# Gated cross attention and mixture-of-experts block: expert weights loaded in four groups on the SP queue, one normalisation moved ahead, five closing sums on TensorE

## The chip, the cores and the metric

The kernel runs on one core of a Trainium2 chip. The metric is device time in microseconds (us), as the median of three runs. PE is TensorE, PEld its weight loads, DVE is VectorE, ACT is ScalarE, POOL is GpSimd, SP is SyncE; a q behind a name (SPq, ACTq, POOLq) is that engine's queue of issued DMAs.

## The reference

```python
x = x + tanh(g_xattn) * cross_attention(layernorm(x), ctx, ctx, gamma)      # 16 batches x 128 rows x 256
x = x + tanh(g_ffn)   * block(layernorm(x), ...)

def block(hidden):                                   # E=32 experts, K=4 of them per row, I=128
    xn = rmsnorm(hidden) ; q, k, v = xn@wq, xn@wk, xn@wv     # 16 query heads, 4 key heads, D=128
    q, k = rotate(q), rotate(k)
    x  = hidden + softmax(causal(q @ k.T / sqrt(D))) @ v @ wo
    xf = rmsnorm(x)
    probs = softmax(xf @ gate_w.T) ; sel = top_k(probs + bias, 4) ; rw = probs[sel] / sum
    moe = sum over the 4 selected e of rw_e * ((silu(xf@weg[e]) * (xf@weu[e])) @ wed[e])
    return x + moe + (silu(xf@wsg) * (xf@wsu)) @ wsd          # the shared expert
```

All values are float32.

## The kernel before

The program is written by hand for each engine; semaphores alone order the engines, and each engine and each DMA queue keeps its written order. It has four stages.

1. Cross attention, batch by batch, in the first quarter of the span.
2. Self attention (`body(b, u)` in the functions `ffn_tensor`, `ffn_scalar`, `ffn_vector` and `ffn_gpsimd`, L1167 and on). `body(b)` works on the heads of batch b and, between them, on the projections of batch b+1 and the routing of batch b-1. DVE makes the normalised rows `zr` of a batch (`dve_norm_rows`, L420), PE transposes them (L262), ACT scales the transpose into `h_t` (L358), PE projects (L288), DVE multiplies by the rotation tables (`dve_rotate`, L435), POOL adds the two products into `k_t` or `q_t` (L549), PE forms the scores (L302), DVE takes row maxima (L446), ACT the exponentials (L387), DVE reciprocals (L453). POOL scatters each row with its weight into the lists `x_rows` of its experts in HBM (L574). Routed rows of 14 batches are stored in `xt_dram` and read back into `wq_sb` (L1138, L1139) for the shared expert (L611, L620).
3. The experts' tiles. 96 tiles of 128 rows: SP loads tile s from `x_rows` into one of eight slots of `wkv_sb` (L1145), PE transposes it (L1276), DVE scales (L1520), PE multiplies by the gate and up weights (L1284), ACT and DVE form the hidden values, PE transposes them (L1295) and multiplies by the down weights (L1301), ACT scales the result (L1385), POOL scatters it into `y_rows` in HBM (L1603). The load of tile s waits until the store of tile s-8 has landed. Tile s uses an expert whose number is at most s.
4. The closing sums. SP gathers the four results of each row, batch by batch, 16 loads of 512 KB (L1162); DVE adds them for eleven batches (L1548, L1551, L1554), POOL for batches 1, 4, 7, 10 and 13 (L1616, L1619, L1622); ACT issues the stores of the output in the order of the batches (L1403).

All experts' gate and up weights stand in one SBUF tensor `gu`. Its second half (`EARLY` = 16 experts and up) serves during self attention as space for `k_t`, `q_t` and `o_t`, each of `k_t` and `q_t` in two copies u = 0 and 1, for even and odd batches. Experts 0 to 15 are therefore loaded early, at 245, by SP, and experts 16 to 31 by ACT's queue behind its wait for the last attention output:

```python
act.wait_ge(fs["y"], NB)
load_expert_weights(act, EARLY, E, wsem2)     # L188 gate, L189 up: 2 MB each
```

In `ffn_vector`, batch 1's `dve_norm_rows` stands behind the five rotations of batch 0. In `ffn_tensor`, `body(0)` transposes batch 1's rows right behind the first scores.

## Time and profile before

| what | us |
| --- | --- |
| median of 3 runs | 966.94 (966.46 to 967.31) |
| the profiled execution, its own time | 968.9 |
| its span | 966.7 |
| cross attention | about 0 to 245 |
| self attention and shared expert | about 245 to 741 |
| experts' tiles | 741 to 931 |
| closing sums and the end | 931 to 966.7 |

The page of the profile puts PE at 850.0 us busy (88%), DVE at 639.2, POOL at 496.4 and ACT at 448.3. Times in the rows are us from the start of the span. In a timeline, the bracket behind a row says how long its engine had been idle and which instruction or DMA ended that. "x8" is a count of merged instructions. A matrix product of float32 with 256 columns stands as two MATMUL records.

### The profile page before, as it was taken

The numbers are of one execution on the slowest core, as the hardware profiler recorded it, in microseconds if no ns is written. First come the engines' busy times: TensorE is split into PE (matmuls) and PEld (weight loads), VectorE is DVE, ScalarE is ACT, GpSimd is POOL, SyncE is SP. The second block draws the span as 40 slices with busy tenths as digits, with TensorE's granted clock in tenths as the row PEclk, the third lists the DMA queues.
The fourth block names the chain that finished last, engine by engine and source line by source line (L and its number), as shares of the span: only waits on it lengthen the run. The fifth ranks groups of instructions, "written<-read, shape, count | busy, mean of one in ns | idle before, by whom it ended". The sixth has DMA issues, their size and how long they took to land.

```text
span 966.7 us, 19875 instructions
## 1 busy us (share of the span) xinstructions
PE 850.0 (88%) x5733; PEld 626.2 (65%) x5733; DVE 639.2 (66%) x1499; ACT 448.3 (46%) x1432; POOL 496.4 (51%) x679
## 2 busy tenths in 40 slices
PE   0699999999799999999999999999896899999930
PEld 0244444445588888888888888888774777777720
DVE  5477777775658778888778878778633453443337
ACT  1134333333246654546654546654563445554420
POOL 7444444421223565555565555566634466666654
PEclk9999999999899999999999999999998999999975
DMA  7766666672830111101111101111314644444346
GB/s 211 187 177 175 170 166 166 157 243 82 254 111 7 45 45 45 39 33 44 44 44 44 38 33 44 44 45 45 116 45 134 194 137 134 132 115 130 118 174 266
DMA packets 77834, 107.07 MB, mean 111 GB/s; under 512 B 11207, under 2 KB 60622, under 8 KB 77521
## 3 DMA queue, kind: packets, MB, share of 16 engines
q1 hardware_dynamic: 61248, 74.14, 27.1%
q0 software_dynamic: 10560, 24.80, 7.3%
q10 hardware_dynamic: 5968, 7.42, 2.5%
q8 instruction: 30, 0.49, 0.2%
q14 instruction: 28, 0.22, 0.1%
HBM read 62.73 MB, written 47.77 MB: 114 GB/s over the span
## 4 chain that ended last, share of the span: by engine, by line
PE 57%; DVE 14%; issue 11%; POOL 9%; DMA 4%; ACT 2%; SPq 2%; POOLq 0%; DVEq 0%; ACTq 0%
PE banks L288 12%; PE banks L331 11%; POOL y_rows L1603 6%; PE banks L302 5%; PE banks L990 4%; PE banks L994 4%; PE banks L320 4%; DVE r_sin L435 3%; PE banks L311 2%; PE banks L1006 2%; PE banks L959 2%; PE banks L1012 2%; PE banks L1284 2%; DVE negmax L843 2%; POOL tick_p L185 1%
## 5 line engine op out<-in xcount | busy, mean ns | idle before, releaser
L549 POOL TENSOR_TENSOR gu<-r_cos,r_sin 128x512 f32<-128x512 f32 x80 | 102.3, 1279 | 174.1 <-DVE r_sin L435 174.1
L288 PE MATMUL banks<-h_t,wq_sb 128*128 128x128 f32 x1024 | 127.5, 278 | 3.6 <-DVE r_sin L435 3.4
L288 PEld LDWEIGHTS banks<-h_t,wq_sb 128*128 128x128 f32 x1024 | 120.5, 192 | 15.5 <-issue 8.1
L1074 ACT ACTIVATE gu<-banks 128x1024 f32<-128x1024 f32 x64 | 65.6, 1024 | 138.1 <-PE banks L994 138.1
L843 DVE TENSOR_REDUCE negmax<-banks 128x2 f32<-128x512 f32 x128 | 84.7, 684 | 54.3 <-PE banks L959 52.6
L1603 POOL DMA_INDIRECT y_rows<-wo_sb,wkv_sb x96 | 95.8, 998 | 41.4 <-POOL tick_p L185 36.3
L331 PE MATMUL banks<-wo_sb,gu 128*128 128x256 f32 x512 | 117.0, 381 | 0.0
L435 DVE TENSOR_TENSOR r_sin<-banks,tab 64x512 f32<-64x512 f32 x160 | 110.2, 689 | 5.0
L1284 PE MATMUL banks<-gu,wo_sb 128*128 x384 | 103.0, 391 | 0.1
L331 PEld LDWEIGHTS banks<-wo_sb,gu 128*128 128x128 f32 x512 | 94.7, 190 | 11.8 <-ACT gu L409 0.2
L387 ACT ACTIVATE pr<-banks,fnegmax 128x128 f32<-128x128 f32 x256 | 90.3, 369 | 18.8 <-DVE fnegmax L446 18.8
L396 ACT ACTIVATE pn<-pr,rsums 128x128 f32<-128x128 f32 x256 | 82.5, 405 | 22.1 <-DVE rsums L453 22.1
L435 DVE TENSOR_TENSOR r_cos<-banks,tab 128x512 f32<-128x512 f32 x80 | 54.9, 687 | 43.3 <-PE banks L288 37.5
L1527 DVE TENSOR_TENSOR wo_sb<-banks,wo_sb 128x128 f32<-128x128 f32 x96 | 28.0, 292 | 78.9 <-ACT wo_sb L1373 74.5
L409 ACT COPY gu<-banks 128x512 f32<-128x512 f32 x64 | 37.6, 587 | 88.9 <-PE banks L320 88.8
L574 POOL DMA_INDIRECT x_rows<-xn,islot x64 | 62.5, 976 | 24.3 <-issue 24.3
L302 PEld LDWEIGHTS banks<-gu 128*128 128x128 f32 x512 | 69.0, 196 | 7.6 <-issue 5.0
L185 POOL TENSOR_TENSOR tick_p<-tick_p 128x1 f32<-128x1 f32 x188 | 40.0, 213 | 64.6 <-ACT wo_sb L1385 32.5
L1284 PEld LDWEIGHTS banks<-gu,wo_sb 128*128 128x128 f32 x384 | 66.2, 192 | 10.2 <-issue 4.0
L785 POOL TENSOR_TENSOR gu<-gu 128x256 bf16<-128x256 f32 x32 | 23.2, 724 | 92.2 <-ACT gu L1093 89.5
L302 PE MATMUL banks<-gu 128*128 128x128 f32 x512 | 69.2, 279 | 0.0
L1373 ACT ACTIVATE wo_sb<-banks 128x128 f32<-128x128 f32 x96 | 26.7, 278 | 85.2 <-PE banks L1284 85.2
(171 smaller groups left out, 1692.2 us busy)
## 6 DMA issues: line engine op xcount, KB each, us to landing
wkv_sb<-x_rows SPq DMA_DIRECT2D x96, 129.0 KB, 2.3
x_rows<-blank SPq DMA_DIRECT2D x32, 258.0 KB, 4.6
gu<-y_rows SPq DMA_DIRECT2D x16, 512.0 KB, 10.1
gu<-q_dram SPq DMA_DIRECT2D x32, 192.0 KB, 3.7
gu<-k_dram SPq DMA_DIRECT2D x32, 192.0 KB, 4.0
dn<-in_wed SPq DMA_DIRECT2D x1, 4096.0 KB, 24.2
k_dram<-gu SPq DMA_DIRECT2D x48, 64.0 KB
q_dram<-gu SPq DMA_DIRECT2D x48, 64.0 KB
```

What stands on the lines that cost most here:

```text
L288: last = nc.tensor.matmul(pj_b[c % 2][:, j * S:(j + 1) * S], w[:, t, at:at + D], h_t[:, t], start=(t == 0), stop=(t == KT - 1))
L302: last = nc.tensor.matmul(s_b[g % 2][:, j * S:(j + 1) * S], q_t[:, u, g * GQ + j], k_t[:, u, g], start=False, stop=(j == GQ - 1))
L331: last = nc.tensor.matmul(m_b[:, 0:H], o_t[:, h], wo_sb[:, h], start=(h == 0), stop=(h == HQ - 1))
L387: nc.scalar.activation(pr[:, g % 2, j], s_b[g % 2][:, j * S:(j + 1) * S], ACT.Exp, bias=row_max[:, g % 2, j:j + 1], accum_out=sums[:, g % ...
L396: nc.scalar.activation(pn[:, j], pr[:, g % 2, j], ACT.Copy, scale=rsums[:, j:j + 1]).then_inc(fs["norm"], 1)
L435: nc.vector.tensor_tensor(dst[to:to + n].rearrange("p (h s) -> p h s", h=GQ), bank[at:at + n].rearrange("p (h s) -> p h s", h=GQ), col[tab ...
L549: nc.gpsimd.tensor_tensor(dst.rearrange("p h s -> p (h s)"), r_cos[:], r_sin[:], ALU.add).then_inc(fs["rope"], 1)
L574: nc.gpsimd.indirect_dma_start(out=x_rows, out_offset=bass.IndirectOffsetOnAxis(ap=islot[:, u, k:k + 1].bitcast(U32), axis=0), in_=xn[:, u ...
L843: nc.vector.tensor_reduce(negmax[:, :, h:h + 1].rearrange("p t a -> p (t a)"), sc_b[h % 2].rearrange("p (t l) -> p t l", t=2), AX.X, ALU.m ...
L1074: nc.scalar.activation(probs[:, unit], t_b[unit % 2].rearrange("p j (t l) -> p j t l", t=2), ACT.Exp, scale=XD ** -0.5).then_inc(xs["exp"], 1)
L1284: last = nc.tensor.matmul(gu_b[(j - 1) % 2][:, 0:2 * I], xt_t[:, (j - 1) % 2, t], gu[:, bass.ds(e, 1), t, :].rearrange("p a n -> p (a n)") ...
L1603: nc.gpsimd.indirect_dma_start(out=y_rows, out_offset=bass.IndirectOffsetOnAxis(ap=xt_int[:, j, H:H + 1].bitcast(U32), axis=0), in_=y_out[ ...
```

## The change

Three things change.

**Weights.** The load of experts 16 to 31 leaves ACT's queue. The key and query space is laid out anew, one copy u after the other, so that copy 0 takes the place of experts 16 to 20 and copy 1 that of experts 21 to 25; the attention output stays on 26 to 29, and 30 and 31 (`SPARE`) lie free. SP loads experts 30 and 31 with the early ones, 16 to 20 when batch 14's scores are done, 21 to 25 when batch 15's are, and 26 to 29 when the last attention output is. A group of five experts is 2 x 0.64 MB, one of four 2 x 0.5 MB. **Rows.** `dve_norm_rows(dve, 1)` moves ahead of batch 0's rotations. **Sums.** The five batches of POOL's closing sums go to PE: four products of the identity with the gathered rows and one with `x1`, summed in a bank, which ACT copies back to `x1` before it issues the store.

```diff
--- before.py
+++ after.py
@@ -192,9 +192,12 @@
 
         gu_flat = gu[:].rearrange("p e t n -> p (e t n)")
         late = gu_flat[:, EARLY * KT * 2 * I:]
-        q_t = late[:, 1024:1024 + 2 * HQ * S].rearrange("p (u h s) -> p u h s", u=2, h=HQ)
+        HEADS = HKV + HQ
+        qk_t = late[:, 0:2 * HEADS * S].rearrange("p (u h s) -> p u h s", u=2, h=HEADS)
+        k_t, q_t = qk_t[:, :, 0:HKV], qk_t[:, :, HKV:HEADS]
         o_t = late[:, 5120:5120 + HQ * S].rearrange("p (h s) -> p h s", h=HQ)
-        k_t = late[:, 0:2 * HKV * S].rearrange("p (u h s) -> p u h s", u=2, h=HKV)
+        BY_U, BY_O = EARLY + 5, EARLY + 10
+        SPARE = BY_O + 4
         v_sb = sb("v_sb", [P, 2, HKV * D])
         wo_sb = sb("wo_sb", [P, HQ, H])
         zr = sb("zr", [P, H])
@@ -590,7 +593,7 @@
 
             if half == 0:
                 if m == 0:
-                    pe.wait_ge(wsem, 6 * 16)
+                    pe.wait_ge(wsem, 8 * 16)
                     pe.wait_ge(fs["cs"], 15 * NB)
                     pe.wait_ge(s_xa[0], 16)
                 elif m == 2:
@@ -1129,14 +1132,22 @@
             sp.dma_start(gu[:, E, :, I:2 * I], wsu.rearrange("(t p) i -> p t i", p=P)).then_inc(wsem, 16)
             sp.dma_start(dn[:, E], wsd).then_inc(wsem, 16)
             load_expert_weights(sp, 0, EARLY, wsem)
+            load_expert_weights(sp, SPARE, E, wsem)
             sp.dma_start(dn[:, 0:E], wed.rearrange("e i h -> i e h")).then_inc(wsem, 16)
             for b in range(STORED):
                 sp.wait_ge(fs["rt"], 2 * b + 2)
                 sp.dma_start(xt_dram[b], xf_t[:].rearrange("p t s -> p (t s)")).then_inc(s_xd, 16)
+            sp.wait_ge(fs["s"], 4 * (NB - 1))
+            load_expert_weights(sp, EARLY, BY_U, wsem2)
             sp.wait_ge(s_xd, 16 * STORED)
             sp.wait_ge(fs["proj"], 6 * NB)
             sp.dma_start(xf_all[:, 0:8], xt_dram[0:8].rearrange("b p n -> p b n")).then_inc(s_xa[0], 16)
             sp.dma_start(xf_all[:, 8:STORED], xt_dram[8:STORED].rearrange("b p n -> p b n")).then_inc(s_xa[1], 16)
+
+            sp.wait_ge(fs["s"], 4 * NB)
+            load_expert_weights(sp, BY_U, BY_O, wsem2)
+            sp.wait_ge(fs["y"], NB)
+            load_expert_weights(sp, BY_O, SPARE, wsem2)
 
             def load_tile(s, row):
                 j = s % NX
@@ -1304,9 +1315,16 @@
 
             for s in range(TILES + SKEW):
                 if s == EARLY:
-                    pe.wait_ge(wsem2, 32)
+                    pe.wait_ge(wsem2, 3 * 32)
                 up(s, s % NX)
                 down(s, s % NX)
+
+            pe.wait_ge(bs["shared"], NB)
+            for n, b in enumerate(pe_batches):
+                pe.wait_ge(s_g[b], 16)
+                for k in range(TOPK):
+                    nc.tensor.matmul(banks[:, n, 0:H], ident, got[:, b, k * H:(k + 1) * H], start=(k == 0), stop=False)
+                nc.tensor.matmul(banks[:, n, 0:H], ident, x1[:, b, :], start=False, stop=True).then_inc(bs["sum_pe"], 1)
 
         def ffn_scalar(act):
             def body(b, u, prep=True, route=True, head=True):
@@ -1385,8 +1403,6 @@
                     nc.scalar.activation(y_out[:, i], y_b[(j - 1) % 2][:, 0:H], ACT.Copy,
                                          scale=xt_in[:, (j - 3) % NX, H + 1:ROW]).then_inc(bs["yo"], 1)
 
-            act.wait_ge(fs["y"], NB)
-            load_expert_weights(act, EARLY, E, wsem2)
             for s in range(8):
                 step(s, s % 8)
             with act.Fori(0, TILES // 8 - 1) as i:
@@ -1396,8 +1412,11 @@
                 step(s, s % 8)
 
             for b in range(NB):
-                if by_pool(b):
-                    act.wait_ge(bs["comb_p"], pool_batches.index(b) + 1)
+                if by_pe(b):
+                    n = pe_batches.index(b)
+                    act.wait_ge(bs["sum_pe"], n + 1)
+                    nc.scalar.copy(x1[:, b, :], banks[:, n, 0:H]).then_inc(bs["comb_act"], 1)
+                    act.wait_ge(bs["comb_act"], n + 1)
                 else:
                     act.wait_ge(bs["comb"], dve_batches.index(b) + 1)
                 act.dma_start(out[b], x1[:, b, :]).then_inc(s_o, 16)
@@ -1440,13 +1459,13 @@
                 if route:
                     dve_slots(dve, b - 1, 1 - u)
 
+            dve_norm_rows(dve, 1)
             nc.vector.memset(counts[:], 0.0).then_inc(fs["init"], 1)
             nc.vector.memset(tick_v[:], 0.0).then_inc(fs["init"], 1)
             nc.vector.memset(counts16[:], 0.0).then_inc(fs["init"], 1)
             dve.wait_ge(fs["init"], 3)
             for r in range(5):
                 dve_rotate(dve, 0, r)
-            dve_norm_rows(dve, 1)
             body(0, 0, route=False, first=True)
             dve.wait_ge(xs["inv2"], 2)
             body(1, 1)
@@ -1610,17 +1629,6 @@
                 for j in range(NX):
                     put(NX * n + NX + j, j, j % 4)
 
-            pool.wait_ge(bs["shared"], NB)
-            for n, b in enumerate(pool_batches):
-                pool.wait_ge(s_g[b], 16)
-                nc.gpsimd.tensor_tensor(got[:, b, 0:2 * H], got[:, b, 0:2 * H], got[:, b, 2 * H:4 * H], ALU.add
-                                        ).then_inc(bs["sum_p"], 1)
-                pool.wait_ge(bs["sum_p"], 2 * n + 1)
-                nc.gpsimd.tensor_tensor(got[:, b, 0:H], got[:, b, 0:H], got[:, b, H:2 * H], ALU.add
-                                        ).then_inc(bs["sum_p"], 1)
-                pool.wait_ge(bs["sum_p"], 2 * n + 2)
-                nc.gpsimd.tensor_tensor(x1[:, b, :], x1[:, b, :], got[:, b, 0:H], ALU.add).then_inc(bs["comb_p"], 1)
-
         with nc.Block() as block:
             @block.sync
             def _(sp):
```

SP's order around the weights; `f_s`, `f_y`, `f_rt` and `f_proj` are the semaphores of scores, attention outputs, routed rows and projections. Before:

```order
L188 DMA gu<-in_weg 128x32x128
L189 DMA gu<-in_weu 128x32x128
L1132 DMA dn<-in_wed 128x32x256
L1135 DMA xt_dram<-xf_t 128x256 [waits f_rt] x14
L1138 DMA wq_sb<-xt_dram 128x8x256 [waits f_proj,xt_stored]
L1139 DMA wq_sb<-xt_dram 128x6x256
L1153 TENSOR_LOAD tile_tab [waits blanks0,scattered1,blanks1,scattered0,b_tab]
```

With the change, from the loads of experts 30 and 31 on:

```order
L188 DMA gu<-in_weg 128x4x128
L189 DMA gu<-in_weu 128x4x128
L1136 DMA dn<-in_wed 128x32x256
L1139 DMA xt_dram<-xf_t 128x256 [waits f_rt] x14
L188 DMA gu<-in_weg 128x10x128 [waits f_s]
L189 DMA gu<-in_weu 128x10x128
L1144 DMA wq_sb<-xt_dram 128x8x256 [waits f_proj,xt_stored]
L1145 DMA wq_sb<-xt_dram 128x6x256
L188 DMA gu<-in_weg 128x10x128 [waits f_s]
L189 DMA gu<-in_weu 128x10x128
L188 DMA gu<-in_weg 128x8x128 [waits f_y]
L189 DMA gu<-in_weu 128x8x128
```

The late groups stand on SP among the stores and loads of the routed rows, and all of them stand ahead of the first tile's load.

DVE's order where self attention begins. Before, from batch 0's last two rotations to the first maxima and the closing division of cross attention:

```order
L435 TENSOR_TENSOR r_sin<-banks,tab 64x512 x2
L435 TENSOR_TENSOR r_cos<-banks,tab 128x512
L435 TENSOR_TENSOR r_sin<-banks,tab 64x512 x2
L420 TENSOR_SCALAR zr<-x,mv,inv 128x256
L446 TENSOR_REDUCE fnegmax<-banks 128x4
L453 RECIPROCAL rsums<-sums 128x4
L446 TENSOR_REDUCE fnegmax<-banks 128x4
```

With the change, from the last statistics of cross attention to batch 0's first rotation:

```order
L885 BN_AGGR mv<-stats 128x2
L423 TENSOR_SCALAR zr<-x,mv,inv 128x256
L1463 MEMSET counts 128x32
L1464 MEMSET tick_v 128x2
L1465 MEMSET counts 128x16
L438 TENSOR_TENSOR r_cos<-banks,tab 128x512
L438 TENSOR_TENSOR r_sin<-banks,tab 64x512 x2
```

The row that makes `zr` moved from behind all five rotations, where `fnegmax` now follows the last of them directly, to ahead of the first; nothing else moved there.

The end of PE's program with the change, from the last tile's product on, `tab` being the identity and `gu` the gathered rows (before, PE's program ended with the tiles):

```order
L1312 ISA
L1312 MATMUL banks<-dn,wo_sb 128x256
L1326 MATMUL banks<-gu,tab 128x256 x4
L1327 MATMUL banks<-x,tab 128x256
L1326 MATMUL banks<-gu,tab 128x256 x4
L1327 MATMUL banks<-x,tab 128x256
```

ACT's last rows before:

```order
L1379 COPY wo_sb<-banks 128x128
L1385 ACTIVATE wo_sb<-banks,wkv_sb 128x256
L1379 COPY wo_sb<-banks 128x128
L1385 ACTIVATE wo_sb<-banks,wkv_sb 128x256 x2
L1403 DMA out_x<-x 128x256 x16
```

And with the change, from the first store on:

```order
L1422 DMA out_x<-x 128x256
L1418 COPY x<-banks 128x256
L1422 DMA out_x<-x 128x256 x3
L1418 COPY x<-banks 128x256
L1422 DMA out_x<-x 128x256 x3
L1418 COPY x<-banks 128x256
```

The store of each such batch now stands behind a copy on ACT, and the stores behind it wait for it in turn.

## Rows read from the trace of the kernel before

**Rows 1.** The chain of waits, 756 to 764: start us, us, what

```profile
756.86 4.70 DMA y_rows<-wo_sb,wkv_sb
761.72 2.03 DMA wkv_sb<-x_rows
```

**Rows 2.** Timeline, 741 to 922: start us, us, engine, line, work [idle before <-releaser]

```profile
741.51 4.82 ACTq L189 DMA_DIRECT2D gu<-in_weu  x1
741.63 6.00 SPq L1145 DMA_DIRECT2D wkv_sb<-x_rows  x8
...
748.59 0.69 PE L1276 MATMUL banks<-tab,wkv_sb 128*128 128x128 f32 x2 [8.49 <-DMA wkv_sb<-x_rows]
749.39 0.42 DVE L1520 TENSOR_TENSOR wo_sb<-banks,lnw 128x256 f32<-128x256 f32 x1 [10.48 <-PE banks L1276]
...
750.47 1.92 PE L1284 MATMUL banks<-gu,wo_sb 128*128 x4
...
764.27 0.42 DVE L1520 TENSOR_TENSOR wo_sb<-banks,lnw 128x256 f32<-128x256 f32 x1 [2.14 <-PE banks L1276]
...
921.68 0.42 DVE L1520 TENSOR_TENSOR wo_sb<-banks,lnw 128x256 f32<-128x256 f32 x1 [0.16 <-PE banks L1276]
```

**Rows 3.** DMA issues: KB each, median us from issue to landing

```profile
wkv_sb<-x_rows SPq DMA_DIRECT2D x96, 129.0 KB, 2.3
...
wq_sb<-xt_dram SPq DMA_DIRECT2D x1, 768.0 KB, 7.2
```

**Rows 4.** DMA queues, 741.6 to 746: packets, MB, share of 16 engines

```profile
q10 hardware_dynamic: 593, 1.21, 96.7%
```

**Rows 5.** Stretch 742 to 746: busy us of each engine, PEclk, DMA share, GB/s

```profile
742.00:746.00 4.00, 0.00 (x0) 0.00 (x0) 0.00 (x0) 0.00 (x0) 0.00 (x0) 0.59 1.01 292
```

**Rows 6.** Timeline, 241 to 266

```profile
241.56 0.69 DVE L435 TENSOR_TENSOR r_cos<-banks,tab 128x512 f32<-128x512 f32 x1 [6.87 <-PE banks L288]
...
254.72 1.46 DVE L420 TENSOR_SCALAR zr<-x,mv,inv 128x256 f32<-128x256 f32 x1
...
256.10 0.68 DVE L446 TENSOR_REDUCE fnegmax<-banks 128x4 f32<-128x512 f32 x1
...
256.24 0.69 PE L262 MATMUL banks<-tab,zr 128*128 128x128 f32 x2 [5.49 <-DVE zr L420]
...
257.48 0.37 ACT L387 ACTIVATE pr<-banks,fnegmax 128x128 f32<-128x128 f32 x1
...
258.85 3.17 PE L288 MATMUL banks<-h_t,wkv_sb 128*128 128x128 f32 x16
259.02 0.18 DVE L453 RECIPROCAL rsums<-sums 128x4 f32<-128x4 f32 x1 [2.24 <-ACT pr L387]
...
265.47 2.05 PE L288 MATMUL banks<-h_t,wq_sb 128*128 128x128 f32 x16 [1.29 <-DVE r_sin L435]
```

**Rows 7.** Timeline, 678 to 704

```profile
678.34 1.05 PE L302 MATMUL banks<-gu 128*128 128x128 f32 x8
...
685.22 0.37 SPq L1138 DMA_DIRECT2D wq_sb<-xt_dram  x1
...
703.46 1.97 PE L611 MATMUL banks<-wq_sb,gu 128*128 128x256 f32 x8
```

**Rows 8.** Timeline, 949 to 961

```profile
949.48 1.75 DVE L1548 TENSOR_TENSOR gu<-gu 128x512 f32<-128x512 f32 x1
...
954.12 1.49 POOL L1616 TENSOR_TENSOR gu<-gu 128x512 f32<-128x512 f32 x1 [1.44 <-DMA gu<-y_rows]
...
959.31 0.68 DVE L1548 TENSOR_TENSOR gu<-gu 128x512 f32<-128x512 f32 x1
...
960.49 0.42 DVE L1554 TENSOR_TENSOR x<-x,gu 128x256 f32<-128x256 f32 x1
```

**Rows 9.** Line L1162, the last two of 16 gathers

```profile
L1162 SPq DMA_DIRECT2D gu<-y_rows x2: 898/1232/1567, 937.9 to 938.8; - x2
...
DMA to landing us min/median/max: 17.8/18.1/18.4
```

More of the change, by code:

```diff
@@ L669, in build @@
             "plan", "count", "tab", "tabp", "xtp", "xt", "gu", "silu", "hid", "htp",
-            "ht", "y", "yo", "base", "sum", "comb", "sum_p", "comb_p", "planp", "held", "shared")}
+            "ht", "y", "yo", "base", "sum", "comb", "sum_pe", "comb_act", "planp", "held", "shared")}
         s_xl = [sem(f"s_xl{i}") for i in range(NX)]
@@ L677, in build, with by_pe @@
             (banks[:, 6], banks[:, 7])
-        def by_pool(b):
+        def by_pe(b):
             return b % 3 == 1 and b < NB - 1
-        dve_batches = [b for b in range(NB) if not by_pool(b)]
-        pool_batches = [b for b in range(NB) if by_pool(b)]
+        dve_batches = [b for b in range(NB) if not by_pe(b)]
+        pe_batches = [b for b in range(NB) if by_pe(b)]
         def in_loop(s):
```

## The prediction

> **What bounds the kernel now.** I read the page first, then the chain of waits, then timelines of the three places that the change touches. On the page PE is busy 88% of the span, so what counts are the stretches in which PE or, at the end, the stores wait. There are three.
>
> Between self attention and the experts' tiles PE stands idle for 8.49 us. SP issues the first tile's load at 741.63, ACT has just issued the second half of the late weights (741.51), and PE's first transpose starts at 748.59 [rows 2]. In the 4.4 us from 741.6 to 746 the weights' queue, q10, moved 1.21 MB and no other queue has a row; it had 96.7% of the DMA engines [rows 4], at 292 GB/s [rows 5]. A tile's load takes 2.3 us in the median [rows 3]; here the first took nearly 7. A little later the chain runs through the store of tile 0, which needs 4.70 us to land, and through the load of tile 8, which waits for it [rows 1].
>
> Where self attention begins PE idles 5.49 us until batch 1's rows are there, and then runs slowly: 16 projection products take 3.17 us at 258.85 and 2.05 us at 265.47 [rows 6]. The rows, made at 254.72, stand on DVE behind all rotations.
>
> At the end the last of the sixteen gathers is issued at 938.8 and lands 18.4 us later, at 957.2 [rows 9], but DVE begins batch 15's sums at 959.31 and ends at 960.91 [rows 8]. DVE is late: one addition of 512 columns takes 0.68 us alone and 1.75 us where it overlaps POOL's [rows 8].
>
> **The late weights, at the tiles.** Without them the first tile's load should take its median 2.3 us from 741.63 and let PE begin at 743.9 or 744.0 in place of 748.59: 4.6 us. PE and ACT have nothing else left there. Bounds: 3.5 us if the eight loads, issued within 6 us, slow each other or the slow clock of PE costs a tile more; 5.0 us if the load lands sooner.
>
> Tile 8 comes next. Tile 0's scaling starts at 749.39 and tile 8's at 764.27, a lap of 14.88 us; the 87 tiles from there to 921.68 take 157.41 us, 1.81 each or 14.5 us a lap [rows 2]. If tile 0's store lands in 2.3 us in place of 4.70 [rows 1], the first lap's own chain shrinks by 2.4 us to 12.5, which lies below an average lap; PE's work and the chance of other waits then hold it. An average lap would give 0.4 us, the whole store 2.4; I take 1.2. What follows depends on tile 8 alone, through the same eight slots, so the gain is carried along and not lost, unless laps change (a rival below). The wait ahead of tile 16 is passed long before in either kernel.
>
> **The late weights, where they go.** Experts 30 and 31 (2 x 0.25 MB) follow the early weights, 430 us ahead of need. The group 16 to 20, 1.31 MB, starts when batch 14's scores end, at 679.4, and needs 4.5 us at 292 GB/s [rows 5], so until 683.9. Behind it on SP stand the two loads of the routed rows, issued at 685.22 [rows 7]. The second lands after 7.2 us [rows 3], so all by 693; the shared expert starts at 703.46 [rows 7]. SP's issue of the group would have to be over 10 us late to be felt. The groups at the end of batch 15's scores and of its attention output go, 1.31 and 1.05 MB or 4.5 and 3.6 us, while SP waits for the last scatters; what waits behind them on SP is the first tile's load, 20 us later. POOL's scatters share the DMA engines meanwhile, but only the last ones, after the groups, are waited for. Cost: nothing, with a cover of 10 us in each place; if a group came to lie on the first tile's load again, all of the 4.6 us would be back.
>
> One rule speaks for a smaller gain. The first row is q10's, alone in 741.6 to 746, with the tile loads already issued [rows 4]. The Trainium skill (DMA: Bandwidth & Descriptors, Queues, rings and completion order) says that each DMA engine takes turns packet by packet between the queues that have work. By it the tiles' loads would have shared from the start and something else would have held the first. No packet of theirs is seen there, so the trace does not agree, but as a mechanism of its own it is rival D.
>
> **Batch 1's rows.** DVE's `zr` of 1.46 us leaves the place ahead of batch 0's first maximum. The maximum starts at 254.72 in place of 256.10, 1.38 us earlier, and ends at 255.40. The exponentials began at 257.48, 0.70 us behind the maximum's end, because ACT was scaling batch 1's transpose; now they follow at once. They and the reciprocal take from 257.48 to 259.02, 1.54 us [rows 6], so the reciprocal starts at 256.96, 2.06 us earlier. Behind it on DVE stand the second maximum, the closing division of cross attention and the first rotation of batch 1, all of the same length as before, and PE's projection at 265.47 waits for that rotation [rows 6]. So 2.06 us arrive there. At its new place the row costs nothing: DVE waits 6.87 us for the second rotation [rows 6]. PE now does its scores and the first two projections early, but then has little until about 263.4. The 8.49 us gap was followed by products at the slow clock (four records of L1284 in 1.92 us [rows 2]), the 5.49 us gap too [rows 6]. If a gap of some 4 us does the same, the projection takes 3.17 us and not 2.05, which takes 1.1 back. I take 0.9 us, with 0 and 2.1 as bounds; from 266 on PE is the chain in either case.
>
> **The closing sums.** Without POOL, DVE's eleven batches take 0.68 + 0.42 + 0.42 us and small gaps, 1.6 us each, less than the gathers' pace, so batch 15 is summed from 957.2 to 958.8, 2.1 us earlier than 960.91. But the stores leave in order, and batch 13's is now PE's. POOL saw batch 13 land at 954.12 [rows 8]. PE has nothing to do in this stage before the sums and then works with gaps, so I price it at the slow clock: two products in 1.92 us [rows 2] make five 4.8 us, until 958.9. ACT's copy of 256 columns is not in these rows; DVE's 0.42 [rows 8] is the nearest, and with its waits I take 0.6, so 959.5. Three stores issued at some 0.4 us each, an estimate, put the last at 960.3 against 960.9 before. That is 0.6 us; with PE at full clock the sums end at 956.5 and DVE decides, 2.1 us. I take 0.8, bounds 0.3 and 2.1. If DVE's sums of batch 15 were hidden altogether, the gathers' landing at 957.2 would still stand.
>
> No row before shows PE and DVE reading the gathered rows together. The Trainium skill (SBUF — State Buffer, SBUF: two separate sides) says that VectorE and GpSimd lock a port pair against each other and that PE has its own ports; it would leave DVE at 0.68 us.
>
> **The sum.** 4.6 + 1.2 + 0.9 + 0.8 = 7.5 us. The profiled execution took 968.9 us (span 966.7) and would take 961.4. It lies 1.96 us above the median of the shown runs, 966.94, so the median should come to 959.4. About 0.2%, 1.9 us, is what a measurement of this kernel can tell from no change.
>
> **Rivals.**
> A, the forecast: every term within its bounds, 957.5 to 961.5. Chance 0.48.
> B: PE at full clock in both new places. The start gives 2.1 and the end 2.1, which makes 10.0 us, 956.9; with the whole 2.4 us of the store 955.7. For it: PE has more to do in both places than before. Against: both slow rows come behind a gap. Chance 0.17.
> C: the tiles give part back. Laps of 14.5 us on average are longer than the bare chain, so single transfers are late again and again; tiles that bunch differently may wait for these elsewhere. Start of the tiles 3.5, no gain in the lap, another 1 us lost later: 7.5 - 3.3 = 4.2 us, 962.7. Chance 0.14.
> D, by the page's rule: the weights only shared, and something else, such as the first use of the slots or the lists' last writes, holds the first tile. At half of 292 GB/s its 129 KB take 0.9 us, 0.5 more than alone, so 0.5 of the 4.6 us are won and 4.1 not: 963.5. Against: [rows 4]. Chance 0.07.
> E, slower: the eight slots' laps get longer. If all eight tiles start close together, loads and stores of neighbours may queue behind each other on the DMA engines lap after lap. There are 11 laps behind the first, of 14.5 us each now. It decides from 0.7 us more a lap (7.5 / 11) on; at 1 us more the time is 959.4 + 11 = 970.4. For it: one lap already took 14.88 us with a store of 4.70 us in it. Against: nothing of a lap's own work changes, and in the first lap the loads' rival is taken away. Chance 0.05.
> F, no change: the terms are won and given back in equal parts, or the late groups on SP hold the routed rows after all; 966 to 968. Chance 0.05.
> The rest, 0.04, is spread around.
>
> **Numbers.** Range 955.2 to 963.8: A, B, most of C and D, and a little of the rest, about 0.85. Faster by over 0.2% 0.90, within 0.05, slower 0.05.
>
> **What would show it.** PE's first tile transpose about 2.3 us behind its load, with no weights on the DMA engines; the scaling of tile 8 some 13.5 us behind that of tile 0; no PE wait for `zr` near 251, and the projection at 265.47 some 2 us earlier and perhaps 3.2 us long; DVE's last additions at 0.68 and 0.42 us, the last one ending near 958.9, and the last store either there or held by batch 13's sum. I would be wrong if the first tile stayed late without the weights, if the shared expert waited for the routed rows, or if laps grew.

## The result and the profile after

| | us |
| --- | --- |
| before, median of 4 runs | 966.7 (965.45 to 967.31) |
| after, median of 4 runs | 954.83 (953.56 to 957.34) |
| ratio after to before | 0.9867, 95% interval 0.9842 to 0.9892 |

The change makes the kernel 12 us faster by the medians (12.9 us by the ratio, 10.4 to 15.3). That is 4.6 us faster than the 959.4 us predicted, and 0.4 us outside the predicted range (955.2 to 963.8). The profiled execution after took 953.56 us with a span of 951.8 us, the one before 968.9 and 966.7 us. The table cuts both spans at the same events. A gain counts in the row in which it arises. All ratios compare undisturbed runs alone; one run of p_weights_only, of 1137.74 us at a granted clock of 0.751, does not enter its ratio.

| stretch (profiled executions) | before | after | gain | predicted |
| --- | --- | --- | --- | --- |
| start to `zr` of batch 0 | 226.92 | 224.72 | 2.20 | none |
| to `zr` of batch 2 | 52.19 | 51.87 | 0.32 | 0.9 |
| to the first tile's load | 462.53 | 462.29 | 0.24 | 0 |
| to the first tile's scaling | 7.76 | 3.01 | 4.75 | 4.6 |
| to tile 8's scaling | 14.88 | 13.14 | 1.74 | 1.2 |
| to tile 95's scaling | 157.41 | 156.87 | 0.54 | 0 |
| to the first gather | 9.35 | 9.31 | 0.04 | 0 |
| to the issue of the last store | 29.91 | 28.29 | 1.62 | 0.8 |
| to the end of the span | 5.80 | 2.25 | 3.55 | 0 |

The sum is 15.0 us. Of the 2.20 us ahead of everything that the change touches, nothing is the change's: in the fourteen profiled executions shown here this point lies anywhere from 224.7 to 226.9, and the profiled execution before is the latest. The execution before lies 2.2 us above its median and the one after 1.3 below its own; with the 0.4 us by which the times differ more than the spans, that is the difference between 15.0 and the medians' 11.9.

**The first tile.** The timeline after, 738 to 757 (start us, us, engine, line, work, idle before and its releaser), answers to [rows 2]:

```profile
738.88 16.57 SPq L1156 DMA_DIRECT2D wkv_sb<-x_rows  x11
...
741.10 1.17 PE L1287 MATMUL banks<-tab,wkv_sb 128*128 128x128 f32 x4 [3.84 <-DMA wkv_sb<-x_rows]
...
741.89 0.84 DVE L1539 TENSOR_TENSOR wo_sb<-banks,lnw 128x256 f32<-128x256 f32 x2 [5.83 <-PE banks L1287]
...
742.56 2.07 PE L1295 MATMUL banks<-gu,wo_sb 128*128 x4 [0.29 <-DVE wo_sb L1539]
...
755.03 0.42 DVE L1539 TENSOR_TENSOR wo_sb<-banks,lnw 128x256 f32<-128x256 f32 x1 [0.16 <-PE banks L1287]
```

The load is issued at 738.88 and PE transposes at 741.10; the scaling follows at 741.89, 3.01 us behind the load's issue instead of 7.76. The chain of waits for 738 to 760 answers to [rows 1]: its summary by line, and its only DMA.

```profile
by line: PE banks L1295 48.2%; PE banks L1312 15.8%; PE banks L1287 14.2%; DMA wkv_sb<-x_rows 9.9%; PE banks L1306 4.5%; issue 3.1%; SPq L1164 2.3%; DVE wo_sb L1539 2.0%; SPq L1156 0.4%; DVEq L1536 0.1%
...
738.88 2.17 DMA wkv_sb<-x_rows
```

No store and no later load of a tile stands in this chain any more. In the list of DMA issues of the whole span (KB each, us to landing), a tile's load takes 2.1 us in place of the 2.3 of [rows 3], and the second load of the routed rows 9.1 us in place of 7.2, with its reader unharmed (the third row of the table).

```profile
wkv_sb<-x_rows SPq DMA_DIRECT2D x96, 129.0 KB, 2.1
...
wq_sb<-xt_dram SPq DMA_DIRECT2D x1, 768.0 KB, 9.1
```

The stretches (busy us of PE, PEld, DVE, ACT, POOL, then PEclk, the DMA share and GB/s) answer to [rows 5] and show what is left to pay in TensorE's clock. PE runs at 0.50 of full speed, 1.2 GHz, from 739.3 to 746.2 and at 1.00 from there on.

```profile
739.32:746.15 6.83, 4.76 (x14) 3.44 (x15) 1.46 (x4) 0.28 (x1) 0.00 (x0) 0.50 0.60 156
258.00:264.80 6.80, 3.57 (x16) 3.52 (x17) 3.19 (x9) 1.91 (x6) 2.92 (x2) 0.50 1.11 315
254.00:258.00 4.00, 1.19 (x6) 0.42 (x4) 3.14 (x5) 3.76 (x18) 0.00 (x0) 1.00 1.06 291
746.20:757.00 10.80, 10.80 (x61) 8.89 (x60) 4.90 (x15) 5.87 (x20) 6.02 (x10) 1.00 0.20 56
```

**Batch 1's rows.** The timeline after, 248 to 267, answers to [rows 6]:

```profile
248.38 0.38 PE L265 MATMUL banks<-tab,zr 128*128 128x128 f32 x2
...
252.52 0.69 DVE L449 TENSOR_REDUCE fnegmax<-banks 128x4 f32<-128x512 f32 x1
...
261.23 3.78 PE L291 MATMUL banks<-h_t,wq_sb 128*128 128x128 f32 x16 [4.24 <-DVE r_sin L438]
```

PE's transposes of batch 1's rows run at 248.38 without any wait, and the projection that began at 265.47 begins at 261.23, of which 2.04 us are more than the 2.20 us of the start. It then takes 3.8 us for the same 16 records that took 2.05 us in [rows 6]: behind a wait of 4.24 us the granted clock is 0.50 from 258 to 264.8. In the execution before, the slow stretch lay from 254.6 to 261.4. Of the 2.04 us, 0.32 are left where DVE makes `zr` of batch 2.

**The closing sums.** The timeline after, 937 to 952, answers to [rows 8]:

```profile
944.10 3.68 PE L1326 MATMUL banks<-gu,tab 128*128 128x256 f32 x8 [1.37 <-DMA gu<-y_rows]
946.15 0.69 DVE L1567 TENSOR_TENSOR gu<-gu 128x512 f32<-128x512 f32 x1 [2.03 <-DMA gu<-y_rows]
946.87 0.42 DVE L1570 TENSOR_TENSOR gu<-gu 128x256 f32<-128x256 f32 x1
...
947.61 0.59 PE L1327 MATMUL banks<-x,tab 128*128 128x256 f32 x2
...
948.24 0.37 ACT L1418 COPY x<-banks 128x256 f32<-128x256 f32 x1 [5.11 <-PE banks L1327]
...
948.64 1.32 ACTq L1422 DMA_DIRECT2D out_x<-x  x3
948.91 0.43 DVE L1573 TENSOR_TENSOR x<-x,gu 128x256 f32<-128x256 f32 x1
```

DVE adds batch 14's rows in 0.69 and 0.42 us with PE's products running beside it, where it took 1.75 us beside POOL's additions. PE's eight records for batch 13 take 3.68 us, so batch 13's copy ends at 948.61 and its store goes at 948.64; the two behind it follow at 949.02 and, right behind batch 15's last addition, at 949.50. The last two gathers answer to [rows 9]:

```profile
L1173 SPq DMA_DIRECT2D gu<-y_rows x2: 1184/1212/1239, 928.0 to 929.2; - x2
...
DMA to landing us min/median/max: 18.1/18.3/18.5
```

In the chain of waits for 935 to 952 the last gather but one, batch 14's, is the longest piece; behind it DVE adds two batches without a pause:

```profile
928.01 18.11 DMA gu<-y_rows
```

The last gather lands at 947.7, 26.5 us after the first one was issued, against 26.2 before. The last store is issued 1.80 us behind that landing, against 3.72. The transfers gave nothing; DVE's lateness was what went.

**Behind the last store.** Here stands what the prediction had not looked at. The chain of waits before ended with DVE's addition at 960.49 [rows 8], 5.8 us ahead of the end of the span, and showed nothing behind it. The line of the block that closes the program does (engine, instruction, count: duration ns min/median/max, first and last start us). Before:

```profile
L1624 POOLq EVENT_SEMAPHORE  x2: 17/17/17, 966.6 to 966.6; - x2
...
L1624 POOLq DRAIN  x1: 9742/9742/9742, 956.8 to 956.8; - x1
...
L1624 ACTq DRAIN  x1: 8/8/8, 962.9 to 962.9; - x1
```

After:

```profile
L1632 POOLq EVENT_SEMAPHORE  x2: 17/17/17, 951.6 to 951.7; - x2
L1632 POOLq DRAIN  x1: 10681/10681/10681, 918.3 to 918.3; - x1
...
L1632 ACTq DRAIN  x1: 8/8/8, 951.5 to 951.5; - x1
```

Each engine ends with a DRAIN, and then all meet. In the kernel before, POOL's takes 9.74 us. It begins at 956.8, as its last addition starts, whose row is this one:

```profile
956.81 0.79 POOL L1622 TENSOR_TENSOR x<-x,gu 128x256 f32<-128x256 f32 x1
```

The addition ends at 957.60 and the DRAIN at 966.51, 8.91 us later; the program ends at 966.75. ACT had its last output landed and its own DRAIN passed at 962.9. So in the kernel before, the end waits 3.6 us for POOL alone. After, POOL's last work, the issue of tile 95's scatter, ends at 920.06, its DRAIN at 928.96, and ACT's last store sets the end.

### The profile page after: what moved, and what is told of

It reads as the page before. It is cut to its first block, busy times and chain, and to the rows that moved or that the text cites. A ratio compares the mean times of both kernels' runs of the same rounds, so it can differ in the third digit from the quotient of the medians.

```text
span 951.8 us, 19969 instructions
## 1 busy us (share of the span) xinstructions
PE 864.1 (91%) x5783; PEld 636.2 (67%) x5783; DVE 630.0 (66%) x1499; ACT 449.8 (47%) x1435; POOL 481.3 (51%) x664
## 4 chain that ended last, share of the span: by engine, by line
PE 62%; DVE 12%; issue 8%; POOL 8%; DMA 5%; SPq 2%; ACT 2%; POOLq 0%; DVEq 0%; ACTq 0%
PE banks L291 13%; PE banks L334 11%; PE banks L305 5%; POOL y_rows L1622 5%; PE banks L323 5%; PE banks L993 5%; PE banks L997 5%; PE banks L1295 4%; DVE r_sin L438 3%; PE banks L314 2%; PE banks L1009 2%; PE banks L962 2%; DMA gu<-y_rows 2%; PE banks L1015 2%; PE banks L1312 2%
## 5 line engine op out<-in xcount | busy, mean ns | idle before, releaser
L323 PE MATMUL banks<-p_t,v_sb 128*128 128x512 f32 x128 | 65.7, 595 | 0.2 <-ACT p_t L406 0.2
```

The source lines that it names most:

```text
L323: nc.tensor.matmul(o_b, v_sb[:, u, g * D:(g + 1) * D], p_t[:].rearrange("p h s -> p (h s)"), start=True, stop=True).then_inc(fs["otp"], 1)
```

## The experiments

The experiments test a theory, T, in three parts: (1) of the 12 us the weights bring 6 (first tile and first lap), the sums 5, of which 3.6 because POOL is done early, the rows nothing that lasts; (2) POOL's DRAIN ends 8.9 us behind its last work and holds the program's end when that is late; (3) what the early rows and the first tiles don't keep, they lose to TensorE's half clock. The rivals were that the end came shorter for another reason (fewer instructions, PE's part in the sums), that the weights gained by their grouping, and that the half clock stands beside a chain that would be no shorter at full clock.

Microseconds gained are worked out from the ratios and the median of before on the same chip (966.7 to 968.1). Under "end" stands the time from the issue of the last store to the end of the span in the profiled execution, and under "POOL" from POOL's last work to the end of its DRAIN.

| kernel | median us | ratio (95% interval) | gain us | end | POOL |
| --- | --- | --- | --- | --- | --- |
| before | 966.7 | | | 5.80 | 8.91 |
| after | 954.83 | 0.9867 (0.9842 to 0.9892) | 12.9 | 2.25 | 8.90 |
| p_weights_only | 960.70 | 0.9934 (0.9912 to 0.9956) | 6.4 | 6.13 | 8.92 |
| p_sums_only | 962.21 | 0.9952 (0.9934 to 0.9970) | 4.6 | 2.27 | 8.90 |
| p_dve_sums | 961.17 | 0.9948 (0.9928 to 0.9969) | 5.0 | 2.14 | 8.90 |
| p_rows_only | 967.05 | 1.0008 (0.9993 to 1.0023) | -0.8 | 6.13 | 8.91 |
| q_one_group | 964.33 | 0.9956 (0.9938 to 0.9974) | 4.3 | 5.34 | 8.92 |
| q_pool_last | 961.04 | 0.9926 (0.9905 to 0.9946) | 7.2 | 8.23 | 8.90 |
| q_pool_mid | 954.31 | 0.9858 (0.9836 to 0.9881) | 13.7 | 2.24 | 8.90 |
| q_warm | 950.95 | 0.9825 (0.9803 to 0.9848) | 16.9 | 2.26 | 8.90 |
| r_after_again | 955.62 | 0.9884 (0.9864 to 0.9903) | 11.2 | 2.12 | 8.90 |
| r_warm_start | 954.03 | 0.9862 (0.9839 to 0.9886) | 13.3 | 2.13 | 8.90 |
| r_warm_tiles | 952.61 | 0.9853 (0.9828 to 0.9878) | 14.2 | 2.25 | 8.90 |
| r_warm_dve | 949.49 | 0.9818 (0.9796 to 0.9840) | 17.6 | 2.12 | 8.90 |

**p_weights_only.** The kernel after with the rows and the sums taken back:

```diff
-            dve_norm_rows(dve, 1)
             nc.vector.memset(counts[:], 0.0)
...
+            dve_norm_rows(dve, 1)
             body(0, 0, route=False, first=True)
...
-            pe.wait_ge(bs["shared"], NB)          # the five sums on PE
+            pool.wait_ge(bs["shared"], NB)        # on POOL, as before
```

> The kernel before with one part of the change: the four groups of weights on SP and the new layout. If the parts add up as in the two traces: 4.75 us at the first tile, 1.75 in the first lap and perhaps 0.5 later, so 6.5 to 7 us faster. If the weights' part were larger than the trace says and POOL's drain nothing: 10 us or more. If something else held the first tile: under 3 us.

Measured: 6.4 us faster (4.3 to 8.5). The scaling follows the load after 2.87 us and the first lap takes 13.6 us.

```profile
740.94 16.90 SPq L1156 DMA_DIRECT2D wkv_sb<-x_rows  x11
...
743.80 0.42 DVE L1529 TENSOR_TENSOR wo_sb<-banks,lnw 128x256 f32<-128x256 f32 x1 [5.59 <-PE banks L1287]
```

The end is still held by POOL:

```profile
L1633 POOLq DRAIN  x1: 9739/9739/9739, 950.9 to 950.9; - x1
...
L1633 ACTq DRAIN  x1: 8/8/8, 956.6 to 956.6; - x1
```

POOL's DRAIN ends at 960.66 and the span at 960.89, with ACT done at 956.6. The two terms of the weights, 5.8 us in the prediction, are borne out.

**p_sums_only and p_dve_sums.** The first is the kernel before with only the five sums on PE. The second gives them to DVE, with nothing new on PE:

```diff
         def by_pool(b):
-            return b % 3 == 1 and b < NB - 1
+            return False
```

> The kernel before with one part of the change: the five closing sums by PE. The two traces say that POOL's last instruction of the program, a drain, ends 8.9 us after POOL's last work in both kernels, at 966.5 of 966.7 before. Theory 1 (the drain is part of the device time): DVE's batch 15 is summed about 1.6 us earlier and the end follows the last store at once, 3.5 us more: 5.1 us faster than before. Theory 2 (only the overlap of DVE's and POOL's additions counts, the drain is hidden behind the host's own end of the program): 1.6 us faster, no more.

> The kernel before with all sixteen closing sums on DVE, none on POOL or PE. DVE needs 16 x 1.6 = 25.6 us from 934.6 and ends near 960.5, where it ends now; the last store leaves where it does now. Theory 1 (POOL's drain holds the end): 3.5 to 4 us faster than before, all of it behind the last store. Theory 2 (the drain does not count): within 0.5 us of before.

Measured: 4.6 us (2.9 to 6.4) and 5.0 us (3.0 to 7.0) faster. Both cut the time behind the last store from 5.80 us to 2.27 and 2.14. DVE alone did better than its expectation (3.5 to 4 us), which had the last store leave where it does now: from the first gather to the last store it took 28.13 us, against 29.91 before and 28.59 with PE's sums. From p_dve_sums, the last addition and the closing line:

```profile
956.68 0.42 DVE L1554 TENSOR_TENSOR x<-x,gu 128x256 f32<-128x256 f32 x1
```

```profile
L1624 POOLq DRAIN  x1: 10512/10512/10512, 926.2 to 926.2; - x1
...
L1624 ACTq DRAIN  x1: 8/8/8, 959.0 to 959.0; - x1
```

That PE takes part is not what brings the gain: DVE alone does all sixteen as early. What counts is that POOL does none.

**p_rows_only.** The kernel before with `dve_norm_rows(dve, 1)` ahead of batch 0's rotations, nothing else:

```diff
+            dve_norm_rows(dve, 1)
             nc.vector.memset(counts[:], 0.0)
...
-            dve_norm_rows(dve, 1)
             body(0, 0, route=False, first=True)
```

> The kernel before with one part of the change: batch 1's normalised rows ahead of batch 0's rotations. Theory 1: the 2.04 us by which the projection starts earlier are lost again because it and what follows run at the slow clock of PE until 3.6 us later; 0.3 us faster. Rival: they are lost to variation between executions, and 1 to 2 us remain.

Measured: 1.0008 (0.9993 to 1.0023), no change. In its profile `zr` of batch 0 to that of batch 2 takes 51.87 us, 0.32 less than before, the same as in the kernel after, so the small rest is there but under what the times can tell. The three parts measured alone add up to 10.2 us (6.4 + 4.6 - 0.8), the whole change to 12.9 and, in r_after_again, 11.2; the intervals are wide enough for that.

**q_pool_last and q_pool_mid.** The kernel after with one addition of one column on POOL at the end, which waits for the landing of the last gather; in the second for that of batch 8:

```diff
+            pool.wait_ge(s_g[NB - 1], 16)         # q_pool_mid: s_g[NB // 2]
+            hold_p()                              # tick_p, 128x1
         with nc.Block() as block:
```

> The changed kernel with one tiny POOL instruction (a one-column addition into a tick, no result changed) that waits for the landing of the last gather, at about 947.7 of a span of 951.8. Theory 1 (POOL's drain ends 8.9 us after POOL's last work and the program ends no sooner): it ends near 957.0, so 5 us slower than the changed kernel, some 7.5 us faster than the kernel before. Theory 2 (the drain is not what held the end, or depends on how much work POOL had there): same as the changed kernel, 12 to 13 us faster than before.

> The same tiny instruction, waiting for the gather of batch 8, which lands near 937. Theory 1: the drain ends near 946.3, ahead of the last store, so nothing is lost: 12 to 13 us faster than before, as the changed kernel. Rival (any POOL work after the stores of the tiles costs): slower than the changed kernel by some us.

Measured: 961.04 against 954.31 us, 6.7 us apart for the place of one small addition; in the profiles 6.0 us of it lie behind the last store (8.23 against 2.24). The profile of q_pool_last, the addition and the closing line:

```profile
952.84 0.69 POOL L185 TENSOR_TENSOR tick_p<-tick_p 128x1 f32<-128x1 f32 x1 [27.70 <-DMA gu<-y_rows]
```

```profile
L1635 POOLq DRAIN  x1: 9637/9637/9637, 952.8 to 952.8; - x1
...
L1635 ACTq DRAIN  x1: 8/8/8, 956.3 to 956.3; - x1
```

The addition ends at 953.53, the DRAIN at 962.42, the span at 962.65; ACT was done at 956.3. In q_pool_mid the DRAIN is over at 945.9 and ACT sets the end:

```profile
L1635 POOLq DRAIN  x1: 9637/9637/9637, 936.2 to 936.2; - x1
...
L1635 ACTq DRAIN  x1: 8/8/8, 951.8 to 951.8; - x1
```

This settles (2): it is not the number of POOL's instructions nor their length, since one of 0.69 us brings the whole delay back, but when the last one ends.

**q_one_group.** The kernel before with its late weights on SP instead of ACT, in one piece of 4 MB behind the last attention output:

```diff
-            act.wait_ge(fs["y"], NB)
-            load_expert_weights(act, EARLY, E, wsem2)
...
+            sp.wait_ge(fs["y"], NB)
+            load_expert_weights(sp, EARLY, E, wsem2)
             def load_tile(s, row):
```

> The kernel before with the late weights as one group of 16 on SP, issued when the last attention output is done (721.8), layout unchanged. Theory 1 (what counts is that the weights are off the DMA engines before the first tile's load): 4.19 MB at 292 GB/s end at 736.2, ahead of the first load at about 739, so 6 to 7 us faster than before, as with four groups. Rival (the groups' early start counts): the load still overlaps the last scatters into the lists and delays them, so that 1 to 4 us of it are lost.

Measured: 4.3 us faster (2.5 to 6.0). The first tile no longer waits for the weights, 2.95 us from load to scaling, but its load is late. Timeline 720 to 748, and SP's waits for 715 to 748 (us in total, times, longest):

```profile
721.30 0.71 SPq L188 DMA_DIRECT2D gu<-in_weg  x1
...
722.46 5.95 SPq L189 DMA_DIRECT2D gu<-in_weu  x1
...
743.80 4.19 SPq L1148 DMA_DIRECT2D wkv_sb<-x_rows  x5
```

```profile
SPq L1154 <- DMA x_rows<-xn,islot: 13.4, 1, 13.4
```

From the last attention output to the first load it is 22.55 us against 19.78 before and 19.88 after: the 4 MB lie beside POOL's last scatters, whose landing the first load waits for. So moving the weights off the tiles is worth most of the term, and cutting them into groups that are through before those scatters is worth the other 2.7 us in the profile (2.1 by the gains, 6.4 against 4.3, whose intervals overlap). That the scatters were slowed by the 4 MB is read from their lying side by side; no run separates it from another cause.

**q_warm, r_warm_start, r_warm_tiles.** The kernel after with products whose results nobody reads: 12 behind the first transposes of batch 0's exponentials, 14 ahead of the first tile, or one of the two sets.

```diff
+        def keep_warm(bank, n):
+            for _ in range(n):
+                nc.tensor.matmul(bank.rearrange("p (h s) -> p h s", h=4), ident16[:],
+                    causal16[:].unsqueeze(1).to_broadcast([P, 4, P]), start=True, stop=True)
...
                 pe_probs_transpose(pe, b, 0)
+                if isinstance(b, int) and b == 0:
+                    keep_warm(m_b, 12)
...
+            keep_warm(banks[:, 2], 14)
             pe.wait_ge(bs["tab"], 5)
```

> The changed kernel with added products into a free bank, whose results nobody reads: 12 of bf16 128x512 behind batch 0's first transposes, 14 ahead of the first tile. They fill the two gaps of PE of some 4 us that are followed by a stretch at half clock. Theory 1 (the clock takes back what the rows gain): PE runs at full clock from the projection on, 1.1 to 1.7 us faster than the changed kernel at the start, and up to 1 us at the tiles; 14 us faster than before. Rival (DVE's chain or the ring of eight slots takes it): same as the changed kernel.

> The changed kernel with only the 12 dummy products at the end of batch 0's route, none ahead of the tiles. Theory: the 1.7 us that the stretch between the scalings of batch 0 and of batch 2 gains when TensorE stays at full clock are additive and stay to the end: the kernel is 1.5 to 2.0 us faster than the changed kernel of this call, and the first lap of the tiles still takes 13 us. Rival (the whole gain of the version with both sets came at the tiles, and the start is absorbed by a later wait): no difference to the changed kernel.

> The changed kernel with only the 14 dummy products ahead of the tiles. Theory: first lap of eight tiles in 11.5 us in place of 13.1, the rows at half clock after the first tile's scaling gone, and the kernel 2 to 3 us faster than the changed kernel of this call; self attention as there (zr of batch 0 to zr of batch 2 in 51.8 us). Rival (the tiles' transfers set their pace, so that a lap saved at the start is given back by the last tile): first to last scaling still 170 us and no difference to the changed kernel.

Measured: q_warm is 16.9 us faster than before (14.7 to 19.1), where 14 were expected. Beside the kernel after on the same chip (r_after_again, 955.62), the set at the start gives 1.6 us and the set at the tiles 3.0 by the medians. The intervals of the ratios overlap for each single set (0.9839 to 0.9886 and 0.9828 to 0.9878, against 0.9864 to 0.9903 for r_after_again) and not for both sets together (r_warm_dve, 0.9796 to 0.9840), so for each single set the profiles have to bear the point. Timeline of q_warm, 228 to 266, and its stretches:

```profile
258.79 2.75 PE L1178 MATMUL banks<-causal,ident 128*128 128x512 bf16 x12
...
263.20 2.05 PE L291 MATMUL banks<-h_t,wq_sb 128*128 128x128 f32 x16 [1.65 <-DVE r_sin L438]
```

```profile
739.00:746.00 7.00, 6.00 (x31) 3.89 (x29) 2.10 (x6) 0.71 (x3) 0.00 (x0) 1.00 0.54 146
257.00:266.00 9.00, 6.05 (x40) 4.33 (x41) 6.78 (x13) 4.87 (x18) 2.92 (x2) 1.00 1.09 303
```

The projection takes 2.05 us in place of 3.78, and `zr` of batch 0 to that of batch 2 takes 50.13 us both here and in r_warm_start, against 51.87 to 52.00 in the six kernels with the early rows and no such products there. That is the 2.06 us predicted to arrive there, now kept (52.19 us in the kernel before). At the tiles the first lap takes 11.54 us in q_warm, r_warm_tiles and r_warm_dve, against 13.1 to 13.9 in the six kernels with grouped weights and no such products there. The scaling follows the load after 2.6 to 2.7 us in place of 3.0, but r_warm_start has 2.65 as well, without the set at the tiles. PE's first four records of gate and up products last 1.13 us there, 2.07 us in the kernel after. So each set shortens its own stretch by what the half clock had cost there, and both together show in the time: T (3) holds, and the rival falls. That the two add up exactly is not shown: the medians on one chip say 1.6 and 3.0 us, 4.6 together, but q_warm ran on another chip, where it is 3.4 us faster than q_pool_mid. The stretch between tile 8 and tile 95 varies from 154.1 to 158.9 us between the fourteen profiled executions, which is why single profiles can't be compared by their spans.

> The changed kernel itself, once more, so that the three beside it have it on their own chip. All theories: 0.985 to 0.988 of the time of before, thus 11.5 to 14.5 us faster. In its profile the time from the last store's issue to the span's end is 2.2 to 2.3 us, and the first lap of eight tiles takes 13.1 us.

Measured: 0.9884, a hair above the stated span, with an interval that covers it; end 2.12 us and a first lap of 13.38 us.

**r_warm_dve.** The version with both sets and with `by_pe` returning False, so that DVE does all sixteen sums, as in p_dve_sums.

> The changed kernel with both sets of dummy products and with all sixteen closing sums on VectorE, none on TensorE or GpSimd. Theory (what the move of the five sums brought is that GpSimd is done early, not that TensorE adds): the time from the last store's issue to the end stays at 2.1 to 2.3 us and the kernel is within 0.5 us of the version with both sets of dummy products and TensorE's sums, 950 to 952 us. Rival (TensorE's sums carry a part of the gain of their own, since VectorE would fall behind the gathers): gather to last store 1 us or more longer than in the version with TensorE's sums, and the kernel slower by as much.

Measured: 949.49 us, 0.5 below the stated span, 17.6 us faster than before (15.5 to 19.7), the same as q_warm by the intervals. From the first gather to the last store it takes 28.28 us; the kernel after and its variants with PE's sums, seven profiled executions, range from 27.93 (q_pool_mid) to 29.23 (q_warm), so DVE alone is no slower.

```profile
945.47 0.42 DVE L1580 TENSOR_TENSOR x<-x,gu 128x256 f32<-128x256 f32 x1
```

```profile
L1639 POOLq DRAIN  x1: 10679/10679/10679, 914.7 to 914.7; - x1
...
L1639 ACTq DRAIN  x1: 8/8/8, 947.8 to 947.8; - x1
```

The rival, that PE's sums carry a gain of their own, falls. This version beats both kernels. Between it and q_warm the times decide nothing, and it is the simpler one.

## Why the prediction was wrong

The direction and the places were right. The sum failed at one step, **the closing sums**, taken at 0.8 us with 2.1 as its upper bound. Its comparison went from last store to last store, 960.9 against 960.3, and took silently that what follows is the same in both. It was not: the kernel before ended 5.80 us behind its last store and the one after 2.25. The missing term was 3.55 us in the profiles, without which the time would be about 958.4 us (954.83 + 3.55, an estimate) and inside the range; the whole edit measured by itself is 4.6 us (2.9 to 6.4). The rows on which it could have been seen were in the trace of before: POOL's DRAIN of 9.74 us, ending 0.24 us ahead of the span. The prediction followed the chain of waits, which knows no DRAIN, and did not ask why the span went on to 966.7 after ACT had passed its own DRAIN, its last store landed, at 962.9.

Step by step:

- **The first tile**, 4.6 us: 4.75. The load lands in 2.17 us, as the median of [rows 3] said.
- **Tile 8**, 1.2 us: 1.74. The size was off, and the reason was another. The prediction took a value between an average lap and the whole of the store's landing; in the trace after, PE is the chain through the whole first lap, and part of it runs at half clock. At full clock (q_warm, r_warm_tiles, r_warm_dve) it is 11.54 us, 2.9 us less than the average lap of 14.5 on which the prediction leaned.
- **Where the weights go**, 0: right. From `zr` of batch 2 to the first tile's load it took 462.53 us before and 462.29 after. The care for the scatters was justified: in q_one_group, with all 4 MB late, the first load goes 2.7 us later.
- **Batch 1's rows**: 2.06 us to arrive at the projection: 2.04. The half clock behind the 4 us gap: right, and dearer than priced. The 16 records took 3.8 us as a piece in place of 2.05, and more products behind them ran slowly; 0.32 us were left in place of 0.9, and no difference in the times.
- **The sums before the last store**, 0.8 us: 1.62. DVE at 0.69 us beside PE was right. The Trainium skill (SBUF — State Buffer, SBUF: two separate sides) says that VectorE and GpSimd share a port pair and that PE has ports of its own; this trace agrees, with 1.75 us beside POOL and 0.69 beside PE. Batch 13 on PE, which the prediction feared as the last, took 4.1 us in place of the 4.8 priced (944.10 to 948.20); its copy ended at 948.6 and so ahead of batch 15's addition, which set the last store.

The rivals: B named the half clock as the thing to watch, and its time of 955.7 to 956.9 came closest, but by luck: PE did run slowly in both new places, and the time came from POOL's DRAIN. C (laps give back) and E (longer laps) did not happen; the laps behind tile 8 took 156.87 us against 157.41, inside their variation. D is refuted by p_weights_only: had the weights only shared the DMA engines with the first tile's load, 0.5 us would have gone there, and 4.9 went (7.76 to 2.87). The rule behind it, turns by packet between queues (the Trainium skill, DMA: Bandwidth & Descriptors, Queues, rings and completion order), does not describe the 4.4 us up to 746, in which the loads' queue q1 has no packet [rows 4]. From there on the trace of before agrees with it, q1 and the weights' q10 moving nearly the same number of packets. Queues from 746 to 750 (packets, MB, share of 16 engines):

```profile
q10 hardware_dynamic: 412, 0.84, 69.4%
q1 hardware_dynamic: 396, 0.37, 37.0%
```

With the weights gone, the first packet of the first tile's load comes 1.0 us behind its issue (p_weights_only, 740.94 to 741.92). Why it came so much later behind the weights, no run here tells.

## What to carry to other kernels

Account for the span to its last microsecond: compare where the chain of waits ends with the end of the span, and look at what each engine does at the line that closes the program. Work on GpSimd should not be the last thing in a kernel; here it was worth 3.6 us to have its last instruction end over 9 us before the end, and a single small addition at the end cost 6.7 us. A stall that is shortened but stays can give back its gain through TensorE's clock in the products behind it; a dozen products nobody reads, placed in the gap, kept 1.7 us at one place and shortened the first lap by 1.5 to 2.4 us at the other.

## What the hardware showed that was not expected

- POOL's DRAIN ended 8.90 to 8.92 us behind POOL's last work in all fourteen profiled executions, whether that work was an addition of 256 columns (before), the issue of a scatter (after) or an addition of one column (q_pool_last). In the executions before and after, the DRAINs of the other engines took 0.008 us (ACT), 0.13 (SP), 0.46 (DVE) and, on PE's weight queue, 0.72 before and 4.10 after. What POOL does in those 8.9 us no run here shows.
- With 4 MB on SP's queue beside them, the last scatters of GpSimd let the first load go 2.7 us later (q_one_group, one execution).
- The first half-clock stretch at the tiles lasted from 739.3 to 746.2 with the first tile early; the first lap takes 13.1 to 13.9 us with a half-clock stretch in it and 11.54 without, for the same eight tiles.
